# Normalised tokens and state outputs stored in blocks of four batches by channel, with other transfer queues and times

### What is the reference?

```python
s = causal_conv(x, decay_w)                      # 32 taps; 126 tokens come out
h = (s @ Wv.T + bv * sum(decay_w)) @ Wo.T + bo   # token mixing
n = layernorm(h)
K = ssm_kernel(log_dt, log_A_real, A_imag, C)    # one kernel of 126 taps per channel
h = h + (causal_conv_per_channel(n, K) + n * D)  # y, the states
n = layernorm(h)
p = softmax(relu(relu(n @ rW1 + rb1) @ rW2 + rb2) @ rW3 + rb3)   # router, 8 experts
h = h + top2_experts_with_capacity(n, p)         # relu(. @ eW1 + eb1) @ eW2 + eb2
```

### Which lines change?

- The normalised tokens, and y over them, lie as blocks of four batches by channel (`p k c b`); `xn` is four batches longer, so that the normalised block lies four batches ahead of its source. The DRAM copy of y has the same order, the router reads one block of it per group and adds it with a strided view.
- GpSimd stores y after each turn of 64 channels, all but the last 32 channels, which go out at the start of the router.
- The kernel rows of the first turn are loaded by GpSimd in the tokens stage, once the kernels are in DRAM; router weights of layer 1 and layer 2 are loaded in the states stage.
- The bias product has 126 rows instead of 64; the added rows meet zeros.

```diff
-        sel = sb("sel", [2 * PART, T], F32R)
-        bias = sb("bias", [2 * PART, 2, C], F32R)
+        sel = sb("sel", [T, T], F32R)
+        bias = sb("bias", [T, 2, C], F32R)
...
-        h1 = xn
+        normed = xn[:, 0:B * C].rearrange("p (k c b) -> p k c b", c=C, b=BLK)
+        h1 = xn[:, BLK * C:(B + BLK) * C].rearrange("p (b c) -> p b c", c=C)
...
-            sp.wait_ge(kern_out, 16)
-            for s in range(2):
-                load_hankel(sp, scratch, hankel, 0, s)
             turn(TURNS, load=False)
-            for s in range(2, HANKEL_SLOTS):
-                load_hankel(sp, scratch, hankel, 0, s)
...
                            kern[:, :, P - T:2 * P]).then_inc(kern_out, 16)
+            pool.wait_ge(kern_out, 16)
+            for s in range(HANKEL_SLOTS):
+                load_hankel(pool, scratch, hankel["rows"], hankel["first_in"][s // 4], 0, s)
...
             def normalise(i, k):
+                if k % 2 == 0 and k:
+                    wait_apart(act, norm_done, 2 * (i * STEP + k), passed_act)
                 for j in range(2):
                     n = 2 * k + j
-                    b = xn[:, bass.ds(2 * (i * STEP + k) + j, 1), :].rearrange("p o c -> p (o c)")
-                    act.activation(b, b, ACT.Identity, bias=shift[:, n:n + 1], scale=rstd[:, n:n + 1])\
+                    b = h1[:, bass.ds(2 * (i * STEP + k) + j, 1), :].rearrange("p o c -> p (o c)")
+                    to = normed[:, bass.ds(2 * i + n // BLK, 1), :, n % BLK].rearrange("p o c -> p (o c)")
+                    act.activation(to, b, ACT.Identity, bias=shift[:, n:n + 1], scale=rstd[:, n:n + 1])\
...
+                if i == 1:
+                    sp.dma_start(raw["w1"][:], A["L0_ffn_rW1"].rearrange("(k p) n -> p k n", p=P)).then_inc(raw_in, 16)
+            sp.wait_ge(toep_ready, TURNS_B * SLOTS)
+            for k in range(HC):
+                sp.dma_start(raw["w2"][:, k], A["L0_ffn_rW2"][k * P:(k + 1) * P]).then_inc(raw2_in[k], 16)
...
+        @block.gpsimd
+        def _(pool):
+            def store(c0, n, upto):
+                pool.wait_ge(y_ready, upto)
+                for k in range(0, B // BLK, 8):
+                    pool.dma_start(y_dram[:, k:k + 8, c0:c0 + n], x[:, k:k + 8, c0:c0 + n]).then_inc(y_stored, 16)
+
+            for i in range(TURNS_B - 1):
+                store(i * HANKEL, HANKEL, (i + 1) * UNITS)
+            store((TURNS_B - 1) * HANKEL, C - Y_LEFT - (TURNS_B - 1) * HANKEL, TURNS_B * UNITS - Y_LEFT // CH)
...
-                        last = pe.matmul(ps[n % BANKS][0:T, c, :], toep[:, n * CH + c, :], xn[:, :, bass.ds(h, 1)].rearrange("p b o -> p (b o)"),
+                        last = pe.matmul(ps[n % BANKS][0:T, c, :].rearrange("p (k b) -> p k b", b=BLK),
+                                         toep[:, n * CH + c, :],
+                                         x[:, :, bass.ds(h, 1), :].rearrange("p k o b -> p k (o b)"),
                                          start=True, stop=True)
...
-            act.wait_ge(y_ready, C // CH // 2)
-            for n in range(4):
-                b = slice(n * B // 4, (n + 1) * B // 4)
-                act.dma_start(y_dram[:, b, 0:P], xn[:, b, 0:P]).then_inc(y_stored, 16)
...
-        LEFT = [slice(0, 4), slice(4, 16), slice(112, B), slice(16, 48), slice(48, 80), slice(80, 112)]
+        LEFT = [slice(0, 1), slice(1, 4), slice(28, 32), slice(4, 12), slice(12, 20), slice(20, 28)]
...
         def left_gone(eng, upto):
+            eng.wait_ge(y_stored, 16 * 16)
             for n in range(upto + 1):
                 eng.wait_ge(left_stored[n], 16)
...
-                sp.dma_start(y_dram[:, LEFT[n], P:C], y_left[:, LEFT[n], P:C]).then_inc(left_stored[n], 16)
+                sp.dma_start(y_dram[:, LEFT[n], C - Y_LEFT:C], y_left[:, LEFT[n], C - Y_LEFT:C]).then_inc(left_stored[n], 16)
...
-            for k in range(HC):
-                sp.dma_start(raw["w2"][:, k], A["L0_ffn_rW2"][k * P:(k + 1) * P]).then_inc(raw2_in[k], 16)
...
-                dve.tensor_tensor(h2[:], h1[:], y[:], ALU.add).then_inc(h2_ready, 1)
+                dve.tensor_tensor(h2[:], h1[:], y[:].rearrange("p c b -> p b c"), ALU.add).then_inc(h2_ready, 1)
```

More of the change, by code:

```diff
@@ L34 @@
 LPAD = 256
+BLK = 4
+Y_LEFT = 32
 HANKEL = 64
@@ L116, with load_hankel @@
 RSTD_STEPS = 2 + 3 * 3
-def load_hankel(eng, scratch, hankel, i, s):
+def load_hankel(eng, scratch, rows, loaded, i, s):
     n = HANKEL // HANKEL_SLOTS
-    rows = bass.AP(scratch["kern"].tensor, (i * HANKEL + s * n) * LPAD, [[1, T], [LPAD, n], [1, P]])
-    eng.dma_start(hankel["rows"][:, s * n:(s + 1) * n, :], rows).then_inc(hankel["loaded"][s], 16)
+    table = bass.AP(scratch["kern"].tensor, (i * HANKEL + s * n) * LPAD, [[1, T], [LPAD, n], [1, P]])
+    eng.dma_start(rows[:, s * n:(s + 1) * n, :], table).then_inc(loaded, 16)
 def phase_tokens(nc, A, scratch, xn, hankel):
@@ L154, in phase_tokens @@
         PART = 32
-        sel_f32 = sb("sel_f32", [2 * PART, T])
-        sel = sb("sel", [2 * PART, T], F32R)
-        bias = sb("bias", [2 * PART, 2, C], F32R)
+        sel_f32 = sb("sel_f32", [T, T])
+        sel = sb("sel", [T, T], F32R)
+        bias = sb("bias", [T, 2, C], F32R)
         w_hi = sb("w_hi", [P, CC, C], F32R)
@@ L460, in _ @@
             for j in range(2):
-                ch.step(dve.tensor_copy(bias[:, j], ps_b[0:2 * PART, 0:C]))
+                ch.step(dve.tensor_copy(bias[:, j], ps_b[0:T, 0:C]))
             for j in range(2):
@@ L608, in _, with phase_states @@
             turn(TURNS, conv_=False)
-def phase_states(nc, A, scratch, xn, hankel, raw1):
+def phase_states(nc, A, scratch, xn, hankel, raw, raw2_in, y_stored):
     CH = 4
@@ L620, in phase_states @@
     assert UNITS * CH == HANKEL and SLOTS == HANKEL_SLOTS
-    y_dram, rows_in, toep_loaded = scratch["y"], hankel["rows"], hankel["loaded"]
+    y_dram, rows_in, first_in, toep_loaded = scratch["y"], hankel["rows"], hankel["first_in"], hankel["loaded"]
+    x = xn[:, 0:B * C].rearrange("p (k c b) -> p k c b", c=C, b=BLK)
     with ExitStack() as ctx:
@@ L627, in phase_states @@
         y_ready = ctx.enter_context(nc.semaphore("y_ready"))
-        y_stored = ctx.enter_context(nc.semaphore("y_stored"))
         raw_in = ctx.enter_context(nc.semaphore("raw_in"))
@@ L634, in _, with turn @@
         def _(sp):
-            def turn(i):
+            for i in range(1, TURNS_B):
                 for s in range(SLOTS):
[L638 to L644, removed]
-            sp.wait_ge(raw_in, 16)
-            sp.wait_ge(y_stored, 64)
+                    sp.wait_ge(toep_ready, (i - 1) * SLOTS + s + 1)
+                    load_hankel(sp, scratch, rows_in, toep_loaded[s], i, s)
+                if i == 1:
[3 more added lines that the diff above has]
+                sp.dma_start(raw["w2"][:, k], A["L0_ffn_rW2"][k * P:(k + 1) * P]).then_inc(raw2_in[k], 16)
+            sp.wait_ge(raw_in, 16)
+        @block.gpsimd
[7 more added lines that the diff above has]
+            store((TURNS_B - 1) * HANKEL, C - Y_LEFT - (TURNS_B - 1) * HANKEL, TURNS_B * UNITS - Y_LEFT // CH)
         @block.vector
         def _(dve):
-            def turn(i):
+            def turn(i, first=False):
                 for s in range(SLOTS):
-                    dve.wait_ge(toep_loaded[s], 16 * (i + 1))
+                    if first:
+                        dve.wait_ge(first_in[s // 4], 64)
+                    else:
+                        dve.wait_ge(toep_loaded[s], 16 * i)
                     wait_apart(dve, y_done, (i - 1) * UNITS + (s + 1) * LD, passed_dve)
@@ L657, in turn @@
                     dve.tensor_copy(toep[:, h, :], rows_in[:, h, T - 1::-1]).then_inc(toep_ready, 1)
-            turn(0)
+            turn(0, first=True)
             with dve.Fori(1, TURNS_B) as i:
@@ L686, in turn, with phase_router @@
                     act.wait_ge(y_done, i * UNITS + n + 1)
-                    act.copy(xn[:, :, bass.ds(h, CH)], ps[n % BANKS][0:T].rearrange("p h b -> p b h")).then_inc(y_ready, 1)
+                    act.copy(x[:, :, bass.ds(h, CH), :],
+                             ps[n % BANKS][0:T].rearrange("p h (k b) -> p k h b", b=BLK)).then_inc(y_ready, 1)
             turn(0)
-            with act.Fori(1, TURNS_B // 2) as i:
+            with act.Fori(1, TURNS_B) as i:
                 turn(i)
-            act.wait_ge(y_ready, C // CH // 2)
-            for n in range(4):
-                b = slice(n * B // 4, (n + 1) * B // 4)
-                act.dma_start(y_dram[:, b, 0:P], xn[:, b, 0:P]).then_inc(y_stored, 16)
-            with act.Fori(TURNS_B // 2, TURNS_B) as i:
-                turn(i)
-def phase_router(nc, A, scratch, w, raw, y_left, result, d):
+def phase_router(nc, A, scratch, w, raw, raw2_in, y_left, y_stored, result, d):
     h1_dram, y_dram, rows_dram, meta_dram = scratch["h1"], scratch["y"], scratch["rows"], scratch["meta"]
@@ L747, in phase_router @@
         h1 = sb("c_h1", [T, GB, C])
-        y = sb("c_y", [T, GB, C])
+        y = sb("c_y", [T, C, GB])
```

(27 more changed lines are left out.)

### Where does the old version spend its time?

How to read it: one execution, slowest core, us unless ns; L and a number is a source line. 1 busy time by engine, 2 the same in 40 slices (tenths; PEclk the granted TensorE clock), 3 DMA queues, 4 the chain that set the end, 5 groups by cost and what they waited for, 6 DMA issues and landing times. The chain is left out here.

```text
span 3241.1 us, 49605 instructions
## 1 busy us (share of the span) xinstructions
PE 3097.3 (96%) x16147; PEld 2584.5 (80%) x16147; DVE 2008.5 (62%) x4337; ACT 1046.5 (32%) x1932; POOL 1190.8 (37%) x1018
## 2 busy tenths in 40 slices
PE   7898579999999999999999999999979999999998
PEld 6777558888888888888888888888758888888887
DVE  6872145556556556556556555565477788778875
ACT  3563223233233332332332332332233233333332
POOL 3920022222222222222222222222246677667755
PEclk9998789999999999999999999999979999999999
DMA  4459541121111211211211211211213323332232
GB/s 124 144 152 232 148 144 29 28 56 28 36 48 28 42 42 28 56 28 28 56 28 28 56 28 28 56 28 34 74 43 83 81 39 70 85 81 55 52 58 31
DMA packets 235840, 203.40 MB, mean 63 GB/s; under 512 B 84194, under 2 KB 214196, under 8 KB 233700
## 3 DMA queue, kind: packets, MB, share of 16 engines
q1 hardware_dynamic: 195830, 173.58, 19.6%
q0 software_dynamic: 21968, 20.19, 5.4%
q10 hardware_dynamic: 17950, 8.46, 0.9%
HBM read 110.05 MB, written 92.14 MB: 62 GB/s over the span
## 5 line engine op out<-in xcount | busy, mean ns | idle before, releaser
L86 PE MATMUL ps_m<-a_hi,w_hi 128*128 128x504 f32 x2048 | 807.4, 394 | 20.3 <-DVE w_lo L849 20.3
L88 PE MATMUL ps_m<-a_hi,w_lo 128*128 128x504 f32 x2048 | 796.0, 389 | 0.0
L87 PE MATMUL ps_m<-a_lo,w_hi 128*128 128x504 f32 x2048 | 795.8, 389 | 0.0
L1002 ACT ACTIVATE relu<-ps_m,rb 128x504 f32<-128x504 f32 x512 | 349.2, 682 | 1221.6 <-PE ps_m L88 1221.6
L971 POOL CAST a_part<-a_rest 128x504 bf16<-128x504 f32 x256 | 182.5, 713 | 1401.9 <-DVE a_rest L1127 1401.9
L86 PEld LDWEIGHTS ps_m<-a_hi,w_hi 128*128 128x128 f32 x2048 | 385.4, 188 | 98.4 <-DVE w_lo L849 20.7
L88 PEld LDWEIGHTS ps_m<-a_hi,w_lo 128*128 128x128 f32 x2048 | 385.1, 188 | 80.1
L87 PEld LDWEIGHTS ps_m<-a_lo,w_hi 128*128 128x128 f32 x2048 | 385.6, 188 | 75.1
L1124 DVE CAST a_part<-relu 128x504 bf16<-128x504 f32 x256 | 108.3, 423 | 533.0 <-ACT relu L1002 531.4
L1733 PE MATMUL ps_o<-d_w,d_a_hi 128*128 128x512 f32 x1216 | 429.0, 397 | 0.0
L1630 ACT ACTIVATE d_relu<-ps_d,d_b 128x512 f32<-128x512 f32 (+1 forms) x320 | 208.3, 666 | 555.9 <-PE ps_d L88 531.2
(11 more groups left out here) (262 smaller groups left out, 4608.0 us busy)
## 6 DMA issues: line engine op xcount, KB each, us to landing
rows_scratch<-rows SPq DMA_DIRECT2D x32, 608.0 KB, 7.3
d_rows<-rows_scratch SPq DMA_DIRECT2D x7, 2432.0 KB, 8.7
w_raw<-in_L_ffn_eW SPq DMA_DIRECT2D x16, 1024.0 KB, 11.7
h_scratch<-xn SPq DMA_DIRECT2D x64, 252.0 KB
rows_in<-kern_scratch SPq DMA_DIRECT2D x32, 504.0 KB
c_h<-h_scratch SPq DMA_DIRECT2D x32, 504.0 KB
c_y<-y_scratch SPq DMA_DIRECT2D x32, 504.0 KB
result<-c_h SPq DMA_DIRECT2D x32, 504.0 KB
```

The source lines that it names most:

```text
L86: pe.matmul(out, w_hi, x_hi, start=start, stop=False)
L87: pe.matmul(out, w_hi, x_lo, start=False, stop=False)
L88: return pe.matmul(out, w_lo, x_hi, start=False, stop=stop)
L1002: act.activation(relu[:, t % RELU], ps_m[t % MM][:, 0:GT], ACT.Relu, bias=bias[:, t:t + 1]).then_inc(relu_done, 1)
```

### How long did it take before?

| | |
|---|---|
| median of the timed runs | 3249.26 us |
| profiled execution, its own time | 3242.92 us |
| its span in the trace | 3241.1 us |
| mean granted TensorE clock | 0.979 |
| TensorE matmul busy | 3097.3 us (96%) |
| VectorE, ScalarE, GpSimd busy | 2008.5, 1046.5, 1190.8 us |
| moved by DMA | 203.40 MB |
| last copy of the tokens stage begins | 243 us |
| last copy of a state's y begins | 382.9 us |
| first product of the router | 403.7 us |

### What was predicted before the run?

TensorE was taken to bound the tokens stage and transfers the states stage; states near 240 us, router layers near 365 and 390, about 52 us sooner with the steady loop unchanged, gave 3,197 us (3,172 to 3,230).

### What happened to the run time?

Change in run time: -0.41%.

The changed kernel takes 3235.7 us (median of five runs, 3234.6 to 3240.2); the kernel before, in the same session, took 3250.7. The ratio is 0.9959, 95% interval 0.9943 to 0.9975: about 13 us less, where 52 were forecast. The profiled execution spans 3233.1 us, 8.0 less than before.

A forecast was written before the change was run, and what follows sets the result against it.

The forecast's parts named there:

- states begin near 240: End of the tokens stage: the states stage was to begin near 240 us instead of 252, from the faster bias product.
- the forecast of 12 us: Tokens stage: a bias product of 126 rows gives back 0.19 us 64 times, about 12 us.
- The states step: States stage: 512 TensorE passes fall from 113 us to about 65; transfers then bound it at 51 + 64 = 115 us.
- The router step: Router start: first layer near 365 us, second near 390 instead of 441.7 after 20 us of waiting for split weights.
- The way to a slower kernel: GpSimd's queue: if each of 16 y stores took 13 us instead of some 4, about 3,265 us; slower had chance 0.05.

### Why was the prediction wrong?

The forecast was 3,197 us; the kernel took 3235.7, only 13 us less than before by the ratio. **The main cause is the tokens stage: it was to end 12 us sooner and ended 20.3 us later (272.4 instead of 252.1 us), which ate the 17.8 us that the states stage won.** The step that failed is "states begin near 240". The second router layer started at 434.7 us instead of the forecast 390: of these 44.7 us, 32.4 lie in the tokens stage, 4.1 between its end and y's load, 7.1 between that load and the first router layer, and 1.1 behind it. Three effects of the change make up the tokens stage's 20.3 us. Each was measured by an edit of its own, in one trace each; as differences of the stage's end they add to 21 us:

- *The burst of kernel rows, +22 us.* The prediction put the first 4 MB of rows, loaded by GpSimd in the tokens stage, at nothing and gave no reason; the DMA engines were half idle there (share 0.50, 156 GB/s, from 194 to 222 us before). But the loads were issued at once, with x loaded only one turn (four pairs of batches) ahead. From 194 to 210 us GpSimd's queue and the queue of x and h moved as many packets (792 and 794), but GpSimd's were larger, so x and h got 0.73 of 3.27 MB. From 194 to 222 us TensorE waited for x four times and did 12 us of work in 28, and its granted clock fell to the lower level (0.50 from 200 to 215 us). With these loads put back to the end of the stage the stop went, the stage ended at 250.3 us and the kernel took 3221.5 us (ratio 0.9935). With the same loads on the same queue, spread over the last four turns, the stage ended at 256.3 and the kernel took 3224.8 us. About 7 of the 22 us come back as transfers of the states stage when the loads are put back. By the ratios the time fell by 8 and by 5 us against the whole change (0.9959).
- *The strided write of the normalised tokens, +10 us.* The prediction did not cost it at all. Writing every fourth place takes ScalarE 1.45 us a pair instead of 1.11, and the loop through ScalarE and VectorE then holds back TensorE. With the write in runs, the rest as with the loads put back, the stage ended at 239.9 instead of 250.3 us, and TensorE waited 12.5 instead of 19.2 us for the low part of its split from 119 us on. How much of that reaches the end depends on the transfers behind it: 4 us there, by medians, and 12 with the loads spread (5.6 by the spans of the profiled executions).
- *The bias of 126 rows, -11 us.* Alone on the kernel before it moved the stage's end from 252.1 to 240.7 us and the time to 3231.9 us (ratio 0.9969). In the whole change the strided write hides it. That the forecast of 12 us fits is partly luck, as two misses cancel. The forecast took 0.19 us for each of 64 products; the filled product also starts sooner behind the one ahead of it (0.12 instead of 0.21 us), so a product gives 0.28 us, 18 in all. And it took TensorE to work without gaps; but TensorE waited 21.2 us for the low part of its split before, and 29.5 with this edit, so some 8 us of the gain were lost again.

The states step held. TensorE's passes over a column of tokens were to go from 0.22 to about 0.117 us and went to 0.11. Transfers were to bound the stage at 115 us from its start to y's landing, and 119.1 us passed to y's load, with the queues busy 93% of the time at 274 GB/s. That the bytes count was shown by loading half of the later rows, in as many loads, 6.2 MB less: the ratio fell from 0.9959 to 0.9901. So doubled product speed bought little, as forecast. The Trainium skill, in "SBUF — State Buffer" (Door 1: The DMA port swizzle), says that memory lines are 16 bytes long and that every access to another line pays. The traces agree in both directions: runs of four float32 halved TensorE's reads, one float32 per line made ScalarE's write longer (1.11 to 1.45 us a pair) and VectorE's sum of h and y too (1.22 to 1.97 us). The prediction counted the faster read, and neither of the two slower accesses.

The router step held in part. From layer 1 to layer 2 it was to take 25 us and took 26.1 (33.5 before), as the weights of layer 2 had landed: TensorE waited 12.98 us for their split instead of 20.28. This is the gain that the two traces show at the end (441.7 to 434.7 us, of 8.0 us of span). From y's load to layer 1 it took 17.1 us instead of the forecast 10. The stores of y by GpSimd and the earlier router weights were not timed alone.

The way to a slower kernel that was named, 13 instead of some 4 us for a store's issue by GpSimd, did not come. No run shows either figure: the median issue took 0.96 us, for 1,008 pieces as for the smaller store of the kernels. But the last two stores of y left 16.6 us late, with no releaser that the profile shows; what held them was not tried.

### What carries over to other kernels?

A half idle set of DMA engines is not a place for a burst: if another queue's loads feed the bounding engine and are buffered only one step ahead, spread the new transfer over many steps or put it where nothing urgent shares the engines. Compare the packets too: with equal counts, the queue of the larger ones got more than three quarters of the bytes here. When a layout is changed for one reader, cost every writer and reader of the tile by its stride, and ask whether the engine that pays has the slack. And time each part of a change of many parts alone: here one of them gave 10 of the 13 us, and two took back most of what the rest had won.

### What did the runs show that was not expected?

- Issuing a transfer on GpSimd cost 0.96 us (median) at each of three sizes: for the store of the kernels (254 KB), the row loads (504 KB) and the y stores (1008 KB).
- A product with 64-row weights between products with 128 rows started 0.09 us later behind the one ahead of it (0.21 against 0.12 us), and the next one 0.19 us later behind it (0.42 against 0.23), than with the same product filled up to 126 rows.
- In the changed kernel GpSimd's last two stores waited 16.6 us, although y was ready for them, and in the five runs that keep its way of storing y 14.5 to 23.3 us. A queue that takes no more while the six stores just before (four of 1008 KB, two of 504 KB) are under way would explain it, but that was only argued.
